# A four-layer gated cross-attention decoder: K parts stored once, tail sums on VectorE, last key tile with all its rows

**Trace summary.** The page is one execution under the profiler, slowest core; times in us unless marked ns, Lnnn a source line. Parts: engine busy times, 40 slices in busy tenths (PEclk is TensorE's granted clock), DMA queues, the critical chain, the costliest instruction groups (busy, mean ns, idle before and its releaser), DMA issues. The chain is left out here.

```text
span 5426.4 us, 73451 instructions
## 1 busy us (share of the span) xinstructions
PE 4970.2 (92%) x26381; PEld 1894.3 (35%) x26390; DVE 4605.6 (85%) x4729; ACT 3093.9 (57%) x6047; POOL 1562.0 (29%) x1205
## 2 busy tenths in 40 slices
PE   8938999999999999999995699999998699999997
PEld 5623454544444454544443222222223222222222
DVE  7549989899998989899986699999994599999995
ACT  3313444444444444444442388888884288888885
POOL 0014656565565656565662100000000200000000
PEclk9968999999999999999996699999997699999998
DMA  0033333242323334232210411111110311111110
GB/s 35 5 105 104 86 94 102 63 128 46 106 70 92 92 82 117 58 112 59 50 28 15 111 25 25 24 24 25 24 19 2 106 24 24 25 28 25 25 20 6
DMA packets 177020, 299.45 MB, mean 55 GB/s; under 512 B 36801, under 2 KB 114765, under 8 KB 173581
## 3 DMA queue, kind: packets, MB, share of 16 engines
q1 hardware_dynamic: 175076, 294.39, 22.0%
q10 hardware_dynamic: 1584, 0.37, 0.0%
HBM read 179.58 MB, written 110.51 MB: 53 GB/s over the span
## 5 line engine op out<-in xcount | busy, mean ns | idle before, releaser
L1762 DVE TENSOR_REDUCE a_mx<-ps 128x1 f32<-128x1024 f32 x1536 | 1815.1, 1220 | 125.2 <-PE ps L1601 110.2
L1711 ACT ACTIVATE a_prob<-ps 128x512 f32<-128x512 f32 (+1 forms) x3264 | 1699.4, 602 | 369.3 <-PE ps L1589 364.5
L1066 ACT ACTIVATE prob<-ps 128x512 f32<-128x512 f32 (+1 forms) x1888 | 974.8, 603 | 1183.0 <-PE ps L951 1182.9
L1169 POOL TENSOR_TENSOR tot_p<-tot_p,prob 128x512 f32<-128x512 f32 (+1 forms) x896 | 1341.6, 1497 | 920.1 <-ACT prob L1066 855.3
L1094 DVE TENSOR_REDUCE mx<-ps 128x1 f32<-128x1024 f32 x896 | 1051.7, 1216 | 152.0 <-PE ps L928 144.0
L1601 PE MATMUL ps<-a_K,a_Q 51*128 51x512 bf16 (+1 forms) x3328 | 1085.6, 386 | 60.8 <-DMA a_Q<-q_stack_dram 48.8
L1117 DVE TENSOR_TENSOR tot_d<-tot_d,prob 128x512 f32<-128x512 f32 x928 | 1055.6, 1137 | 88.0 <-ACT prob L1066 37.5
L1589 PE MATMUL ps<-a_Q,a_K 51*128 51x512 bf16 (+1 forms) x3264 | 991.7, 384 | 70.6 <-ACT a_prob L1711 64.5
L1625 PE MATMUL ps<-a_prob,a_V 128*9 128x512 f32 x6528 | 935.5, 598 | 10.9 <-ACT a_acc L1695 10.9
L962 PE MATMUL ps<-prob,V 128*64 128x512 f32 (+1 forms) x3776 | 934.0, 605 | 0.0
L950 PE MATMUL ps<-QA,KA 128*128 128x512 f32 (+1 forms) x1888 | 805.8, 427 | 0.0
(11 more groups left out here) (400 smaller groups left out, 3016.5 us busy)
## 6 DMA issues: line engine op xcount, KB each, us to landing
a_K<-k_stack_dram SPq DMA_DIRECT2D x64, 600.4 KB, 5.8
k_hi_dram<-hi_s SPq DMA_DIRECT2D x112, 256.0 KB, 2.0
k_lo_dram<-lo_s SPq DMA_DIRECT2D x112, 256.0 KB, 2.0
KA<-k_hi_dram SPq DMA_DIRECT2D x64, 384.0 KB, 4.3
KA<-k_lo_dram SPq DMA_DIRECT2D x64, 384.0 KB, 5.6
KB<-k_hi_dram SPq DMA_DIRECT2D x64, 384.0 KB, 6.6
k_bf_dram<-bf_s SPq DMA_DIRECT2D x112, 128.0 KB, 1.7
KM<-k_bf_dram SPq DMA_DIRECT2D x32, 448.0 KB, 7.2
```

Source lines behind the costliest of these rows:

```text
L1066: nc.scalar.activation(prob[0:r, batch % 2, t % BATCH, :], c.banks(n % 3)[0:r, :], ACT.Exp, scale=SCALE).then_inc(exped, 1)
L1169: nc.gpsimd.tensor_tensor(tot_p[0:r, u % 2, :], tot_p[0:r, u % 2, :], p, ALU.add).then_inc(totalled_p, 1)
L1711: nc.scalar.activation(prob[0:r, batch % 2, t % BATCH, :], c.banks(n % 3)[0:r, :], ACT.Exp, scale=SCALE).then_inc(exped, 1)
L1762: nc.vector.tensor_reduce(mx[:, u % 2, j, i % FULL:i % FULL + 1], c.banks(slot(step), 2), AX.X, ALU.max).then_inc(maxed, 1)
```

**Timings so far.**

- time, median of 3 runs: 5421.14 us (5421.08 to 5428.84)
- profiled execution: 5428.17 us, span 5426.4 us
- TensorE matmuls busy: 4970.2 us, 92%
- VectorE busy: 4605.6 us, 85%
- ScalarE busy: 3093.9 us, 57%
- GpSimd busy: 1562.0 us, 29%
- mean busy share of the DMA queue with most traffic: 22.0%
- granted TensorE clock, mean: 0.952

**Task.**

```python
# layer 2 attention (layer 3 is the same without mask and projection biases)
Q = (q_x @ Wq + bq).reshape(B, L, H, Dh).transpose(0, 2, 1, 3)
K = (k_x @ Wk + bk).reshape(B, -1, H, Dh).transpose(0, 2, 1, 3)
V = (v_x @ Wv + bv).reshape(B, -1, H, Dh).transpose(0, 2, 1, 3)
sc = jnp.einsum('bhqd,bhkd->bhqk', Q, K) / jnp.sqrt(jnp.float32(Dh))
mask = jnp.mean(jnp.abs(energy), axis=-1) > THRESHOLD
sc = jnp.where(mask[:, None, None, :], sc, -jnp.inf)
w = jnp.nan_to_num(jax.nn.softmax(sc, axis=-1), nan=0.0)
o = jnp.einsum('bhqk,bhkd->bhqd', w, V).transpose(0, 2, 1, 3).reshape(B, L, D)
return o @ Wo + bo
...
x = x + jnp.tanh(g_xattn[2]) * _L2_xattn_ref(_layernorm(x, axis=-1), ctx_1024, ctx_1024, ctx_1024, ...)
```

**Patch.** The K parts are stored once per key chunk (one DMA instead of three) and the load of a head's K repeats them by three DMAs instead of one; the Q parts are stored in three DMAs as before, in an order that matches, and loaded by three. Each operand has 59 rows instead of 51. Two rows of ones come from DRAM, written during layer 1's feed-forward net, instead of from GpSimd. The four partial sums are added by VectorE ahead of one spreading matmul. The last key tile is weighed with all 128 rows of V and of the weights in layers 1, 2 and 3, where V's rows beyond the keys are zero.

```diff
@@ -773,6 +773,7 @@
                 nc.vector.memset(ones_col[:], 1.0)
+                nc.vector.memset(V[:, TILES - 1, :], 0.0)
                 for tile in QB:
...
@@ -958,10 +959,10 @@
                     for t in tiles_of(b):
-                        r, g = rows_of(t), t % 2
+                        g = t % 2
                         last = nc.tensor.matmul(c.banks(ACC)[DH * g:DH * (g + 1), :],
-                                                V[0:r, t, DH * side:DH * (side + 1)],
-                                                prob[0:r, (BATCHES * u + b) % 2, t % BATCH, :], start=(t < 2),
+                                                V[:, t, DH * side:DH * (side + 1)],
+                                                prob[:, (BATCHES * u + b) % 2, t % BATCH, :], start=(t < 2),
                                                 stop=(t + 2 >= TILES), skip_group_check=True)
...
@@ -1233,7 +1234,7 @@
     TOP = 3
-    ROWS = TOP + 6 * DH
+    ROWS = TOP + 7 * DH
     VW = DH + 1
...
@@ -1275,6 +1276,9 @@
             return P if t < ST - 1 else LAST
+
+        def stores_by(n):
+            return 16 * sum(3 if jobs[m][0] == "q" else 1 for m in range(n % DEPTH, n + 1, DEPTH))
...
@@ -1349,7 +1353,7 @@
                         if n >= DEPTH:
-                            act.wait_ge(stored[n % DEPTH], 48 * (n // DEPTH))
+                            act.wait_ge(stored[n % DEPTH], stores_by(n - DEPTH))
                         nc.scalar.activation(part[:, n % DEPTH, 0, 0:k], c.banks(n % 4)[:, 0:k], ACT.Identity,
...
@@ -1437,17 +1441,17 @@
                     link = Chain(pool, cleared)
-                    link(nc.gpsimd.memset(keepv[:], 0.0 if masked else 1.0))
+                    link(nc.gpsimd.memset(V[:, ST - 1, :, :], 0.0))
+                    link(nc.gpsimd.memset(keepv[:], 0.0))
                     if masked:
...
                     else:
+                        link(nc.gpsimd.memset(keepv[:, 0:ST - 1], 1.0))
+                        link(nc.gpsimd.memset(keepv[0:LAST, ST - 1:ST], 1.0))
                         nc.gpsimd.memset(mask_t[:], 0.0).then_inc(mask_ready, 1)
                         nc.gpsimd.engine_nop().then_inc(kept, 2)
-                    for tile in K:
-                        for base in (0, MROW):
-                            link(nc.gpsimd.memset(tile[base:base + 2, :].bitcast(FP32), TWO_ONES))
                     nc.gpsimd.tensor_copy(V[:, :, :, DH], keepv[:].unsqueeze(2).to_broadcast([P, ST, HEADS]))
...
@@ -1469,36 +1473,35 @@
-                CLEARS = (3 if masked else 1) + 2 * len(K) + 3 * len(Q) + 3 + 1 + BATCH
+                CLEARS = 4 + 3 * len(Q) + 3 + 1 + BATCH
...
                             sp.wait_ge(mask_ready, 1)
-                            sp.dma_start(mask_dram[0:(ST - 1) * P].rearrange("(t p) -> t p", p=P), mask_t[0:ST - 1, :]
+                            sp.dma_start(top_dram[2, 0:(ST - 1) * P].rearrange("(t p) -> t p", p=P), mask_t[0:ST - 1, :]
                                          ).then_inc(mask_stored, 16)
-                            sp.dma_start(mask_dram[(ST - 1) * P:S].unsqueeze(0), mask_t[ST - 1:ST, 0:LAST]
+                            sp.dma_start(top_dram[2:3, (ST - 1) * P:S], mask_t[ST - 1:ST, 0:LAST]
                                          ).then_inc(mask_stored, 16)
                         sp.wait_ge(lo_out, n + 1)
-                        dst = (q_stack if kind == "q" else k_stack)[:, :, a:a + k]
-                        cuts = part[:, n % DEPTH, :, 0:k]
-                        if kind == "q":
-                            copies = [(0, 3, cuts), (3, 2, cuts[:, 0:2, :]), (5, 1, cuts[:, 0:1, :])]
+                        cuts, done = part[:, n % DEPTH, :, 0:k], stored[n % DEPTH]
+                        if kind == "k":
+                            sp.dma_start(k_stack[:, :, a:a + k], cuts).then_inc(done, 16)
                         else:
-                            copies = [(0, 3, cuts[:, 0:1, :].to_broadcast([P, 3, k])),
-                                      (3, 2, cuts[:, 1:2, :].to_broadcast([P, 2, k])), (5, 1, cuts[:, 2:3, :])]
-                        for first, count, src in copies:
-                            sp.dma_start(dst[:, first:first + count, :], src).then_inc(stored[n % DEPTH], 16)
+                            for i in range(2):
+                                sp.dma_start(q_stack[i, :, :, a:a + k], cuts[:, i:i + 1, :].to_broadcast([P, 3, k])
+                                             ).then_inc(done, 16)
+                            sp.dma_start(q_stack[2, :, 0, a:a + k], cuts[:, 2, :]).then_inc(done, 16)
                     sp.wait_ge(mask_stored, 32)
...
                         for base in (0, MROW):
-                            sp.dma_start(tile[base + 2:base + 3, :], mask_dram.unsqueeze(0)).then_inc(top_in, 16)
+                            sp.dma_start(tile[base:base + TOP, :], top_dram).then_inc(top_in, 16)
                     for g in range(BATCH):
...
                     for i in range(DEPTH):
-                        sp.wait_ge(stored[i], 48 * len(jobs[i::DEPTH]))
+                        sp.wait_ge(stored[i], stores_by(max(n for n in range(len(jobs)) if n % DEPTH == i)))
                     sp.wait_ge(top_in, 16 * (2 * len(K) + BATCH))
...
@@ -1535,10 +1538,25 @@
             def loads_by(u):
-                return sum(2 if v % HALVES == 0 else 1 for v in range(u % 3, u + 1, 3))
+                return sum(6 if v % HALVES == 0 else 3 for v in range(u % 3, u + 1, 3))
...
             def _(sp):
+                def load_k(h, base, done):
+                    heads = slice(h * DH, (h + 1) * DH)
+                    for i in range(2):
+                        rows = K[h % 2][base + TOP + 3 * i * DH:base + TOP + 3 * (i + 1) * DH, :]
+                        sp.dma_start(rows, k_stack[heads, :, :].rearrange("d b n -> (d b) n")).then_inc(done, 16)
+                    sp.dma_start(K[h % 2][base + TOP + 6 * DH:base + ROWS, :], k_stack[heads, 0, :]).then_inc(done, 16)
+
+                def load_q(u, base, done):
+                    h, f = divmod(u, HALVES)
+                    heads, cols = slice(h * DH, (h + 1) * DH), slice(f * CH, (f + 1) * CH)
+                    for i in range(2):
+                        rows = Q[u % 3][base + TOP + 3 * i * DH:base + TOP + 3 * (i + 1) * DH, :]
+                        sp.dma_start(rows, q_stack[i, heads, :, cols].rearrange("d b n -> (d b) n")).then_inc(done, 16)
+                    sp.dma_start(Q[u % 3][base + TOP + 6 * DH:base + ROWS, :], q_stack[2, heads, 0, cols]).then_inc(done, 16)
+
                 def sort_out(u):
...
@@ -1554,24 +1572,16 @@
                         if f == 0:
-                            sp.dma_start(K[h % 2][MROW + TOP:MROW + ROWS, :],
-                                         k_stack[h * DH:(h + 1) * DH, :, :].rearrange("d b n -> (d b) n")
-                                         ).then_inc(max_in[k % 3], 16)
-                        sp.dma_start(Q[k % 3][MROW + TOP:MROW + ROWS, :],
-                                     q_stack[h * DH:(h + 1) * DH, :, f * CH:(f + 1) * CH].rearrange("d b n -> (d b) n")
-                                     ).then_inc(max_in[k % 3], 16)
+                            load_k(h, MROW, max_in[k % 3])
+                        load_q(k, MROW, max_in[k % 3])
                     if k >= 1:
...
                         if f == 0:
-                            sp.dma_start(K[h % 2][TOP:ROWS, :],
-                                         k_stack[h * DH:(h + 1) * DH, :, :].rearrange("d b n -> (d b) n")
-                                         ).then_inc(exp_in[u % 3], 16)
-                        sp.dma_start(Q[u % 3][TOP:ROWS, :],
-                                     q_stack[h * DH:(h + 1) * DH, :, f * CH:(f + 1) * CH].rearrange("d b n -> (d b) n")
-                                     ).then_inc(exp_in[u % 3], 16)
+                            load_k(h, 0, exp_in[u % 3])
+                        load_q(u, 0, exp_in[u % 3])
                     if k >= 4:
...
@@ -1621,9 +1631,9 @@
                     for t in range(BATCH * b, min(BATCH * b + BATCH, ST)):
-                        r, g = rows_of(t), t % BATCH
-                        last = nc.tensor.matmul(c.banks(ACC)[32 * g:32 * g + VW, :], V[0:r, t, u // HALVES, :],
-                                                prob[0:r, (BATCHES * u + b) % 2, g, :], start=(t < BATCH),
+                        g = t % BATCH
+                        last = nc.tensor.matmul(c.banks(ACC)[32 * g:32 * g + VW, :], V[:, t, u // HALVES, :],
+                                                prob[:, (BATCHES * u + b) % 2, g, :], start=(t < BATCH),
                                                 stop=(t + BATCH >= ST), skip_group_check=True)
...
@@ -1633,11 +1643,9 @@
                     n = heads_of(f)
-                    pe.wait_ge(out_in[f], 16 * OUT_MOVES * n)
-                    for g in range(BATCH):
```

(52 more changed lines are left out.)

**Effect.** New time over old: 0.9822, so faster.

The changed kernel takes 5328.01 us (median; 5325.86 to 5331.11) against 5423.8 us for the kernel before on the same chips (5421.08 to 5428.84). The ratio is 0.9822, with a 95% interval of 0.9806 to 0.9837. The profiled execution took 5331.11 us, with a span of 5329.4 us, 97.0 us less than before; it is the longest of the four executions measured.

The account below looks back on a forecast made before the run. TensorE's issue order and ScalarE's exponential were taken to bind each other in layers 2 and 3. Gains of 61, 18 and 14 us sum to 93, taken as 90 after VectorE's share, giving 5331 us, range 5312 to 5360.

Parts of the forecast that it names:

- Last key tile, layers 2 and 3: Weighing in layers 2 and 3: with 128 rows three tiles run side by side, 0.95 us per unit, 61 us.
- Last key tile, layer 1: Weighing in layer 1: two column groups are used in turn, the odd tile runs alone either way, no gain.
- First stage: First stage, layers 2 and 3: one store per key chunk relieves SyncE's issue, 9 us per layer, 18 us.
- the prediction's next step: First stage: with one store per chunk the engines set the pace, about 2.1 us a chunk with waits.
- Last unit: Last unit, layers 2 and 3: a quarter of the spreading matmuls remains, shortening ScalarE's idling, 7 us per layer, 14 us.
- Given back to VectorE: VectorE reduces maxima for most of each unit, so some gain is lost: 90 us taken from 93.
- The rival at 5435 us: Full tile still runs alone; load issues and VectorE's additions stall TensorE as much as stores save; chance of slower 0.01.

**Why the prediction was right.**

The prediction was 5331 us, the time is 5328.01 us. That the two lie 3 us apart is in part luck: the gains of the first stage and of the last unit came out about 2 us smaller than predicted, and layer 1, put at nothing, and VectorE, put at a loss of 3 us, made up for them. The main cause of the gain is the last key tile of layers 2 and 3: with that alone changed, the kernel before went from 5425.66 to 5366.18 us, 59.5 of the 95.8 us. A unit here is one head with one half of the queries (32 in each layer); ScalarE takes the exponential of the scores that TensorE computes.

- **Last key tile, layers 2 and 3, predicted 61 us: right in size and reason.** The reading was that a batch of three tiles, each in a column group of its own, is run in two turns because the last tile has 4 rows where the others have 128, and that ScalarE pays for the second turn. With 128 rows a unit takes 0.94 us less in layer 2 and 0.98 us less in layer 3 (29.2 and 30.3 us over 31 units), and ScalarE's stall at that place goes from 1.25 to 0.30 us. What the trace of before could not say is what "different" means. With 64 rows (5389.9 us) the tile ran alone, as with 4; with 96 rows (5329.42 us) it ran beside the others. So it isn't the amount of work, nor an equal count of rows, but on which side of a boundary between 64 and 96 rows the tile lies. The Trainium skill, page "TensorEngine Tiling (Array Packing)", section "Tiling Modes", lists modes with 128, 64 and 32 rows and says that a change of mode drains TensorE, a change of tile within a mode doesn't. The traces of 4, 64 and 128 rows agree, with these 0.94 to 0.98 us per unit; that of 96 rows agrees if 96 rows run in the 128-row mode, which the page does not say.
- **Last key tile, layer 1, predicted nothing: wrong by 4.3 us.** The step was that the last batch's odd tile runs alone either way, since two column groups are used in turn. Its matmuls do take a turn of their own in both kernels, but the change of height isn't free: from the batch's first weight load to the next work it took 2.00 us with the 4-row tile and 1.86 us with 128 rows, 0.14 us for each of 32 units. With 128 rows the odd tile's first weight load came 0.48 us after the batch's first, while the other two tiles ran; with 4 rows it came only after 1.01 us. With 4 rows put back in layer 1 alone, the changed kernel took 5331.82 us; that is 3.8 us more with overlapping intervals, so it is the traces that show it.
- **First stage, predicted 18 us: right in size, the reason only in part.** This stage projects keys and queries and stores their parts. With its new stores, loads and rows of ones alone the kernel took 5407.72 us, 15.9 us less than before. But the step "SyncE needs 24.95 us to issue 27 stores" misread a merged row: the row spans the gaps between the issues. The line's own issues have a median of 0.523 us, so 27 of them are some 14 us, as the trace of the kernel before shows (minimum, median and maximum in ns):

```profile
L1492 SPq DMA_DIRECT2D k_stack_dram<-a_part x27: 359/523/958, 3011.5 to 3036.0; - x27
```

  In the same stretch the 16 DMA engines were 78% busy at 264 GB/s, and ScalarE waited for stores to land before it could overwrite one of four part buffers (1.2 to 3.0 us at most chunks). In the changed kernel's stretch they were 46% busy at 157 GB/s, but ScalarE still waited 0.7 to 2.1 us for stores to land at every chunk. So the prediction's next step, that with one store per chunk the engines' own work sets the pace, did not come about either. The shortest and the longest of these waits in the changed kernel:

```profile
3005.67 0.69 ACT L1357 ACTIVATE a_part<-ps,a_bk 128x512 bf16<-128x512 f32 x1 [0.71 <-DMA k_stack_dram<-a_part]
...
3013.55 0.69 ACT L1357 ACTIVATE a_part<-ps,a_bk 128x512 bf16<-128x512 f32 x1 [2.09 <-DMA k_stack_dram<-a_part]
```

  The windows of the kernel before and then of the changed one (PE, PEld, DVE, ACT, POOL busy us, granted clock, DMA share, GB/s):

```profile
3011.50:3036.50 25.00, 6.24 (x27) 3.56 (x25) 9.73 (x18) 6.72 (x17) 6.28 (x7) 0.68 0.78 264
```

```profile
3002.70:3019.60 16.90, 5.64 (x24) 3.11 (x23) 9.22 (x16) 6.71 (x17) 6.27 (x7) 0.74 0.46 157
```

  The traces speak for a loop of cutting, storing and landing through four buffers as the pace, before and after, and not for SyncE's issue alone. What shortened the loop stays open: the change halves the bytes stored and takes the number of stores to a third, and no run separates the two. A chunk, counted as the prediction counted it, now takes 1.88 us (16.91 / 9), for which 2.1 us had been assumed; the row holds only eight intervals from one store to the next, and these are about 2.0 us each. Ahead of the first scores 1.15 us is given back: from the first K load's issue to the first matmul it is 8.34 us, with six loads issued for it, and was 7.19 us with two.
- **Last unit, predicted 14 us: right in the main, slightly large, and the clock's part in it was not seen.** The step was that ScalarE stands for 4.42 and 7.05 us behind two groups of matmuls that add the four partial sums and spread them over the heads' rows, and that a quarter of them remains. Putting the four matmuls of each group back into the changed kernel cost 11.9 us (5339.86 us). But the length of the stalls is the clock's too. The eight instructions of such a group took 3.69 us in layer 3 of the kernel before, with a granted clock of 1.00 (2.4 GHz), and those of the next group 7.18 us with 0.50 (1.2 GHz):

```profile
5354.10 3.69 PE L1638 MATMUL ps<-a_sums,a_spread 16*128 16x512 f32 x8
5360.59 7.18 PE L1638 MATMUL ps<-a_sums,a_spread 15*120 15x512 f32 x8
```

  ScalarE's stalls behind them were 3.35 and 7.05 us. What is left after the change depends on when VectorE's sums arrive and on the clock. In the profiled execution of the changed kernel TensorE waited 1.84 us for them in layer 3, and the granted clock was 0.60 over 9 us from 5262 us on:

```profile
5263.99 2.07 PE L1647 MATMUL ps<-a_sums,a_spread 16*128 16x512 f32 x2 [1.84 <-DVEq L1736]
...
5266.64 1.57 ACT L1719 ACTIVATE a_prob<-ps 128x512 f32<-128x512 f32 x3 [3.86 <-PE ps L1599]
```

  So layer 3's last unit gained 4.5 us where layer 2's gained 11.4 us, and at 39.55 us it was hardly shorter than with the matmuls put back (39.77 us); with 4 rows put back in layer 1 alone, which leaves this stage as it is, it took 34.98 us.
- **Given back to VectorE, predicted 3 us: nothing.** VectorE was taken to be nearly the limit of a unit. The 31 units ahead of the last became shorter by the whole second turn, and VectorE's waits for scores became shorter (the idle time before its reductions of maxima fell from 125.2 to 72.5 us).
- **The rival at 5435 us did not come about.** It held that the full tile still runs by itself and that loads and additions cost what the stores save; the tile ran beside the others, and the stores kept 15.9 us. The figure of 5435 us was not worked out from rows.

Tile, stores, sums and layer 1 measured one by one add up to 59.5 + 15.9 + 11.9 + 3.8 = 91.1 us, of 95.8 us; the remaining 5 us are within the spread of the runs (5361 to 5370 us with the tile alone, for one) and of the last units.

**What to carry to other kernels.**

Matmuls that are meant to run side by side in column groups kept their overlap here with 96 or 128 rows beside 128, and lost it with 4 or 64: pad the ragged last tile with zeroed rows instead of shortening it; the zeroing lengthened no stage here. Where the weight loads of one batch appear in two groups nearly a microsecond apart, look for such a mix. A merged row of DMA issues is a span, so take the time of one issue before calling the issuing engine the limit, and look at which wait ends last and at the DMA engines' share.

**What the runs showed of the hardware that was not expected.**

- A tile of 64 rows beside tiles of 128 rows was as slow as one of 4 rows (5389.9 us), and one of 96 rows as fast as one of 128 (5329.42 us).
- In layer 1, where the last tile's matmuls took a turn of their own either way, the change from 128-row to 4-row weights and on to the next work still cost 0.14 us (2.00 against 1.86 us): the 4-row tile's weight load waited until 1.01 us after the batch's first, the 128-row tile's was issued after 0.48 us.
- TensorE's granted clock fell while it was busy without a gap: during the spreading matmuls on 15 rows in the kernel before, TensorE was busy for 8.00 of 8.00 us and the granted clock was 0.50, the lower level of 1.2 GHz, a few us after 4.54 us of matmuls on 16 rows; the stretch before these ran at 1.00. The windows of the kernel before (columns as above):

```profile
4101.00:4110.00 9.00, 7.84 (x60) 1.61 (x60) 2.05 (x3) 8.26 (x17) 0.00 (x0) 1.00 0.06 11
...
4119.00:4127.00 8.00, 8.00 (x18) 2.25 (x20) 3.98 (x6) 0.95 (x3) 0.00 (x0) 0.50 0.00 0
```
